# A graph layer's edge sums: turned as raw f32 and split behind the turn, and the first bias moved into a matmul

**Profile.** One profiled execution on the slowest core, in us unless ns is written; L12 is line 12 of the kernel. 1 busy time (PEld: TensorE's weight loads), 2 busy tenths in 40 slices (PEclk: granted clock), 3 DMA queues, 4 the chain that ended last, 5 costly groups with the idle time before them and its releaser, 6 DMA issues.

```text
span 1629.2 us, 37042 instructions
## 1 busy us (share of the span) xinstructions
PE 1592.4 (98%) x8289; PEld 1363.3 (84%) x8289; DVE 1462.3 (90%) x4870; ACT 1295.9 (80%) x2152; POOL 992.9 (61%) x549
## 2 busy tenths in 40 slices
PE   8999999999999999999999999999999999999994
PEld 7899888888888888888888888888888888888883
DVE  8799689999998999999899999989999988888986
ACT  3255788888888888888888888888888888888883
POOL 5337888888888888788888878888888200000000
PEclk9599999999999999999999999999999999999997
DMA  6754334545445454444545444454544323223222
GB/s 241 280 178 95 63 51 90 97 97 93 94 94 97 89 95 97 92 93 95 97 89 96 97 92 93 96 96 90 96 98 90 89 87 88 81 85 90 83 65 67
DMA packets 263536, 162.74 MB, mean 100 GB/s; under 512 B 172883, under 2 KB 230722, under 8 KB 263502
## 3 DMA queue, kind: packets, MB, share of 16 engines
q1 hardware_dynamic: 97102, 151.84, 32.1%
q0 software_dynamic: 166400, 10.51, 12.7%
HBM read 81.23 MB, written 80.19 MB: 99 GB/s over the span
## 4 chain that ended last, share of the span: by engine, by line
PE 95%; DVE 3%; DMA 1%; issue 0%; ACT 0%; SPq 0%; DVEq 0%; ACTq 0%
PE bank L619 11%; PE bank L620 11%; PE bank L621 11%; PE bank L604 6%; PE bank L578 6%; PE bank L582 6%; PE bank L580 6%; PE bank L581 6%; PE bank L579 6%; PE bank L606 6%; PE bank L605 5%; PE bank L631 5%; PE bank L513 5%; PE bank L591 4%; PE bank L492 3%; DVE h L788 2%
## 5 line engine op out<-in xcount | busy, mean ns | idle before, releaser
L459 POOL DMA_INDIRECT node_sums<-sums_out,rows_out x400 | 903.2, 2258 | 211.3 <-issue 204.4
L719 ACT ACTIVATE h<-bank,b_col 128x500 f32<-128x500 f32 x400 | 270.8, 677 | 196.0 <-PE bank L621 196.0
L1000 DVE TENSOR_TENSOR h_lo<-h,h_hi 128x500 fp32r<-128x500 f32 x400 | 270.3, 678 | 125.5 <-ACT h_hi L724 122.6
L620 PE MATMUL bank<-h_lo,w_hi 128*128 128x500 f32 x800 | 311.2, 389 | 0.0
L621 PE MATMUL bank<-h_hi,w_lo 128*128 128x500 f32 x800 | 311.2, 389 | 0.0
L619 PE MATMUL bank<-h_hi,w_hi 128*128 128x500 f32 x800 | 311.0, 389 | 0.0
L724 ACT ACTIVATE h_hi<-h 128x500 fp32r<-128x500 f32 x400 | 249.1, 623 | 16.2
L950 DVE TENSOR_SCALAR out_rows<-y_rows,mean,rstd 125x128 f32<-125x128 f32 x800 | 255.5, 374 | 1.1 <-DMA out<-out_rows 1.0
L692 ACT ACTIVATE h<-bank,b_col 128x500 f32<-128x500 f32 x400 | 247.6, 673 | 2.6 <-PE bank L582 1.8
L978 DVE TENSOR_TENSOR h_lo<-h,h_hi 128x1000 fp32r<-128x1000 f32 x200 | 240.1, 1200 | 10.1 <-ACT h_hi L709 9.7
L709 ACT ACTIVATE h_hi<-h 128x1000 fp32r<-128x1000 f32 x200 | 208.2, 1041 | 0.0
(11 more groups left out here) (105 smaller groups left out, 2942.4 us busy)
## 6 DMA issues: line engine op xcount, KB each, us to landing
x_in<-xT SPq DMA_DIRECT2D x200, 250.0 KB, 4.8
out<-out_rows SPq DMA_DIRECT2D x200, 250.0 KB
node_sums<-out_rows SPq DMA_DIRECT2D x30, 625.0 KB, 8.0
agg_in<-node_sums SPq DMA_DIRECT2D x200, 93.8 KB
edges<-edge_rows SPq DMA_DIRECT2D x50, 187.5 KB
node_sums<-sums_out,rows_out POOLq DMA_INDIRECT x400, 4.8
yT<-target_rows SPq DMA_DIRECT2D x2, 195.3 KB
w_raw<-W SPq DMA_DIRECT2D x1, 256.0 KB, 4.5
```

The costliest lines, as they stand in the source:

```text
L459: nc.gpsimd.indirect_dma_start(table, bass.IndirectOffsetOnAxis(ap=rows_out[:, b, u:u + 1], axis=0), sums_out[:, b, u, :], None, bounds_ch ...
L620: nc.tensor.matmul(o, w2_hi[:, t, cols], h1_lo[:, d, t, :], start=False, stop=False)
L719: nc.scalar.activation(h2[:, m, :], l2_ps[m][:, 0:GROUP], ACT.Silu, bias=b2_col[:, m:m + 1]).then_inc(h2_ready, 1)
L1000: nc.vector.tensor_tensor(h2_lo[:, d, m, :], h2[:, m, :], h2_hi[:, d, m, :].bitcast(F32), ALU.subtract).then_inc(h2_lo_ready, 1)
```

**Starting point.**

- measured time, median of 3: 1624.29 us (1623.43 to 1633.19)
- span of the profiled execution: 1629.2 us
- TensorE matmuls busy: 1592.4 us (98%)
- TensorE weight loads busy: 1363.3 us (84%)
- VectorE busy: 1462.3 us (90%)
- ScalarE busy: 1295.9 us (80%)
- GpSimd busy: 992.9 us (61%)
- chain that ended last: TensorE 95%, VectorE 3%, DMA 1%
- granted TensorE clock: full from the second fortieth of the span to the last but one

**Computes.**

```python
agg_edge = jax.ops.segment_sum(edge_attr, edge_index[1], num_segments=N_NODES)   # [100000, 48]
collected = jnp.concatenate([x, agg_edge], axis=1)                               # [100000, 176]
h = silu(collected @ W1 + b1)                                                    # W1 [176, 256]
h = silu(h @ W2 + b2)                                                            # W2 [256, 256]
new_u = x + (h @ W3 + b3)                                                        # W3 [256, 128]
out = layernorm(x + new_u, axis=-1)
```

**Patch.** The edge sums are no longer split before the turn. TensorE turns `agg_in` itself, in transpose mode, raw f32, a group earlier than before (s+2); 66 stationary columns are taken where 48 would do, so the 18 behind the last block come from padding that is filled with zeros. ScalarE then copies the 48 turned rows to fp32r as rows 0 to 47 of `aggT`, and VectorE subtracts that copy from the turned sums in PSUM into rows 64 to 111, the low part. Rows 48 to 63 of `aggT` hold ones; row 48 of the weights holds b1, and rows 49 to 63 zeros, so that the bias comes out of the edge matmuls, which now read 112 rows for 96. The two SiLUs of layer 1 become one of 1000 columns over two neighbouring banks, and the order of layer 1's matmuls is changed: six on x, then four on the edges. The edge sums are loaded one step earlier. GpSimd fills three buffers ahead of the setup.

```diff
-TURNED = NODES_P + 1
+TURNED = NODES_P
+AGG_PAD = 18
+TURN_COLS = EDGE_DIM + AGG_PAD
...
-        agg_in = sb("agg_in", [NODES_P, AGG_RING, NODES_J, EDGE_DIM])
-        agg_hl = sb("agg_hl", [NODES_P, 2, NODES_J, 2, EDGE_DIM], F32R)
-        aggT = sb("aggT", [2 * EDGE_DIM, 2, GROUP], F32R)
+        agg_in = sb("agg_in", [NODES_P, AGG_RING, NODES_J * EDGE_DIM + AGG_PAD])
+        aggT = sb("aggT", [128, 2, GROUP], F32R)
...
+            nc.gpsimd.memset(w1e_raw[:], 0.0).then_inc(rows_made, 1)
...
+            nc.gpsimd.memset(agg_in[:], 0.0).then_inc(ones_made, 1)
+            nc.gpsimd.memset(aggT[:].bitcast(F32), 1.0).then_inc(ones_made, 1)
...
                     pe.wait_ge(x_lo_ready, s.done(0))
-                    pe.wait_ge(aggT_ready, s.done(0))
+                    if s.has(-1):
+                        pe.wait_ge(h1_ready, s.done(-1))
+                    half = [slice(m * 128, (m + 1) * 128) for m in range(HALVES)]
                     for m in range(HALVES):
-                        cols = slice(m * 128, (m + 1) * 128)
-                        if s.has(-1):
-                            pe.wait_ge(h1_ready, s.done(-1, per=2, plus=m + 1))
                         o = l1_ps[m][:, 0:GROUP]
-                        nc.tensor.matmul(o, w1x_hi[:, cols], x_hi[:, d, :], start=True, stop=False)
-                        nc.tensor.matmul(o, w1x_hi[:, cols], x_lo[:, d, :], start=False, stop=False)
-                        nc.tensor.matmul(o, w1x_lo[:, cols], x_hi[:, d, :], start=False, stop=False)
-                        nc.tensor.matmul(o, w1e_hi[:, cols], aggT[:, d, :], start=False, stop=False)
-                        nc.tensor.matmul(o, w1e_lo[:, cols], aggT[:, d, :], start=False, stop=True)\
-                            .then_inc(l1_done, 1)
-                if s.has(1):
-
-                    d = (s.off + 1) % 2
-                    pe.wait_ge(agg_split, s.done(1))
-                    if s.has(0):
-                        pe.wait_ge(aggT_ready, s.done(0))
+                        nc.tensor.matmul(o, w1x_hi[:, half[m]], x_hi[:, d, :], start=True, stop=False)
+                        nc.tensor.matmul(o, w1x_hi[:, half[m]], x_lo[:, d, :], start=False, stop=False)
+                        nc.tensor.matmul(o, w1x_lo[:, half[m]], x_hi[:, d, :], start=False, stop=False)
+                    pe.wait_ge(agg_lo_ready, s.done(0))
+                    both = slice(0, LO_ROWS + EDGE_DIM)
+                    for m in range(HALVES):
+                        nc.tensor.matmul(l1_ps[m][:, 0:GROUP], w1e_hi[both, half[m]], aggT[both, d, :],
+                                         start=False, stop=False)
+                    for m in range(HALVES):
+                        last = nc.tensor.matmul(l1_ps[m][:, 0:GROUP], w1e_lo[both, half[m]], aggT[both, d, :],
+                                                start=False, stop=True)
+                    last.then_inc(l1_done, 1)
+                if s.has(2):
+
+                    pe.wait_ge(agg_landed[s.slot(2, AGG_RING)], s.landed(2, AGG_RING))
+                    if s.has(1):
+                        pe.wait_ge(agg_lo_ready, s.done(1))
                     for j in range(NODES_J):
-                        last = nc.tensor.matmul(
-                            aggT_ps[0:2 * EDGE_DIM, j * TURNED:(j + 1) * TURNED],
-                            agg_hl[:, d, j, :, :].rearrange("p h c -> p (h c)"),
-                            ident_r[:], start=True, stop=True)
+                        last = nc.tensor.transpose(
+                            aggT_ps[0:TURN_COLS, j * TURNED:(j + 1) * TURNED],
+                            agg_in[:, s.slot(2, AGG_RING), j * EDGE_DIM:j * EDGE_DIM + TURN_COLS],
+                            ident[0:NODES_P, 0:TURNED])
                     last.then_inc(aggT_done, 1)
...
-                    for m in range(HALVES):
-                        act.wait_ge(l1_done, s.done(0, per=2, plus=m + 1))
-                        nc.scalar.activation(h1[:, m, :], l1_ps[m][:, 0:GROUP], ACT.Silu,
-                                             bias=b1_col[:, m:m + 1]).then_inc(h1_ready, 1)
-                if s.has(1):
-
-                    d = (s.off + 1) % 2
-                    act.wait_ge(aggT_done, s.done(1))
+                    act.wait_ge(l1_done, s.done(0))
+                    nc.scalar.activation(h1[:], l1_both[:, :, 0:GROUP], ACT.Silu).then_inc(h1_ready, 1)
+                if s.has(2):
+
+                    d = s.off % 2
+                    act.wait_ge(aggT_done, s.done(2))
                     nc.scalar.activation(
-                        aggT[:, d, :].rearrange("p (j q) -> p j q", j=NODES_J),
-                        aggT_ps[0:2 * EDGE_DIM, 0:NODES_J * TURNED].rearrange("p (j q) -> p j q", j=NODES_J)
+                        aggT[0:EDGE_DIM, d, :].rearrange("p (j q) -> p j q", j=NODES_J),
+                        aggT_ps[0:EDGE_DIM, 0:NODES_J * TURNED].rearrange("p (j q) -> p j q", j=NODES_J)
                         [:, :, 0:NODES_P], ACT.Copy)\
-                        .then_inc(aggT_ready, 1)
+                        .then_inc(agg_hi_ready, 1)
...
-                if s.has(2):
-
-                    d = s.off % 2
-                    dve.wait_ge(agg_landed[s.slot(2, AGG_RING)], s.landed(2, AGG_RING))
-                    if s.has(0):
-                        dve.wait_ge(aggT_done, s.done(0))
-                    nc.vector.tensor_copy(agg_hl[:, d, :, 0, :], agg_in[:, s.slot(2, AGG_RING), :, :])\
-                        .then_inc(agg_hi_ready, 1)
...
                     dve.wait_ge(agg_hi_ready, s.done(2))
-                    nc.vector.tensor_tensor(agg_hl[:, d, :, 1, :], agg_in[:, s.slot(2, AGG_RING), :, :],
-                                            agg_hl[:, d, :, 0, :].bitcast(F32), ALU.subtract).then_inc(agg_split, 1)
+                    nc.vector.tensor_tensor(
+                        aggT[LO_ROWS:LO_ROWS + EDGE_DIM, d, :].rearrange("p (j q) -> p j q", j=NODES_J),
+                        aggT_ps[0:EDGE_DIM, 0:NODES_J * TURNED].rearrange("p (j q) -> p j q", j=NODES_J)
+                        [:, :, 0:NODES_P],
+                        aggT[0:EDGE_DIM, d, :].rearrange("p (j q) -> p j q", j=NODES_J).bitcast(F32),
+                        ALU.subtract).then_inc(agg_lo_ready, 1)
```

More of the change, by code:

```diff
@@ L57 @@
 ZERO_PARTS = 30
+WEIGHT_DMAS = 8
 ZERO_PER_FOUR = 5
 CHUNK_PARTS = {2: (0, 1), 3: (2, 3), 4: (), 5: (), 6: (4,), 7: (5,), 8: (6,), 9: (7,), 10: (8,), 11: (9,),
-               12: (), 13: (10, 11), 14: (), 15: (12, 13)}
+               12: (), 13: (10, 11), 14: (), 15: (12,)}
 PART_CHUNKS = len(CHUNK_PARTS)
@@ L126, in build_gnn @@
         ident = sb("ident", [128, 128])
-        ident_r = sb("ident_r", [NODES_P, TURNED], F32R)
         pick = sb("pick", [128, chunks + 1])
@@ L132, in build_gnn @@
         w1x_raw = sb("w1x_raw", [128, HID])
-        w1e_raw = sb("w1e_raw", [2 * EDGE_DIM, HID])
+        w1e_raw = sb("w1e_raw", [LO_ROWS + EDGE_DIM, HID])
         w2_raw = sb("w2_raw", [128, HALVES, HID])
@@ L136, in build_gnn @@
         w1x_hi, w1x_lo = sb("w1x_hi", [128, HID], F32R), sb("w1x_lo", [128, HID], F32R)
-        w1e_hi, w1e_lo = sb("w1e_hi", [2 * EDGE_DIM, HID], F32R), sb("w1e_lo", [2 * EDGE_DIM, HID], F32R)
+        w1e_hi, w1e_lo = (sb(n, [LO_ROWS + EDGE_DIM, HID], F32R) for n in ("w1e_hi", "w1e_lo"))
         w2_hi, w2_lo = sb("w2_hi", [128, HALVES, HID], F32R), sb("w2_lo", [128, HALVES, HID], F32R)
         w3_hi, w3_lo = sb("w3_hi", [128, HALVES, NODE_DIM], F32R), sb("w3_lo", [128, HALVES, NODE_DIM], F32R)
-        b1_col, b2_col = sb("b1_col", [128, HALVES]), sb("b2_col", [128, HALVES])
+        b2_col = sb("b2_col", [128, HALVES])
         silu_probe = sb("silu_probe", [128, 1])
@@ L210, in build_gnn @@
         zeros = out_rows[:].rearrange("p g j c -> p (g j c)")
-        bank = [ctx.enter_context(nc.psum_tensor(f"bank{i}", [128, 512], F32)) for i in range(8)]
+        l1_both = ctx.enter_context(nc.psum_tensor("l1_both", [128, HALVES, 512], F32))
+        bank = [l1_both[:, 0, :], l1_both[:, 1, :]]
+        bank += [ctx.enter_context(nc.psum_tensor(f"bank{i}", [128, 512], F32)) for i in range(2, 8)]
         l1_ps, l2_ps = bank[0:2], bank[2:4]
@@ L230, in build_gnn @@
         dve_setup, RANGES_DONE, ROWS_DONE, REACH_DONE = sem("dve_setup"), 5, 7, 11
-        NEED_DONE, NEEDS_READY, SETUP_DONE = 13, 14, 15
+        NEED_DONE, NEEDS_READY = 13, 14
+        rows_made, ones_made = sem("rows_made"), sem("ones_made")
         pool_setup = sem("pool_setup")
@@ L244, in build_gnn @@
         out_stored = [sem(f"out_stored{r}") for r in range(OUT_RING)]
-        agg_hi_ready, agg_split, aggT_done, aggT_ready = (
-            sem("agg_hi_ready"), sem("agg_split"), sem("aggT_done"), sem("aggT_ready"))
+        aggT_done, agg_hi_ready, agg_lo_ready = sem("aggT_done"), sem("agg_hi_ready"), sem("agg_lo_ready")
         x_hi_ready, x_lo_ready = sem("x_hi_ready"), sem("x_lo_ready")
@@ L257, in build_gnn @@
```

(51 more changed lines are left out.)

**Effect.** The kernel now needs 1.6% more time.

The changed kernel takes 1653.6 us against 1626.3 for the one before, a ratio of 1.016 (1.013 to 1.019): slower, and above the range that was given. The executions of a kernel lie in clumps some 7 us apart, as TensorE's clock stands at half for longer or shorter in the setup, and executions disturbed for much longer (one of the changed kernel, of 1745.2 us, which its median still counts) are left out of the ratio. The table of times has the clock full from the second fortieth of the span on; the first trace of the kernel before shows otherwise, a granted clock of 0.50 from 40 to 75 us.

A forecast was written before the change was run, and what follows sets the result against it. The prediction took TensorE to bound the kernel: the edge turns add 0.08 us a step, 16 us in 200 steps, and the rest lies off the path, with under 1 us ahead of the loop. It gave 1639 us, between 1616 and 1646.

The forecast's parts named there:

- TensorE is the bound, and only its time counts in the loop.: Node loop: TensorE shows no idle time worth counting, the chain of waits is 95% TensorE, so only TensorE time counts.
- The edge turns would run at the pace of the result's turns, with the data that stream and not the weight load setting it.: Four edge turns: moving f32 data set about 0.107 us each, from about 0.09; 66 stationary columns save nothing.
- The size, 16 us: Loop: four edge turns take 0.44 us, 0.08 more in a step, 16 us in 200 steps.
- The rival, transposes held up by their load and one cycle a column: Edge turns: load limits them, one column a cycle; 0.28 us, 0.08 less in a step, time 1609 us; no chance given.
- The rest lies off the path: Other engines: VectorE even, ScalarE gains some 0.2 us, both with idle time in a step; GpSimd fills under 1 us.
- The fills on GpSimd: Ahead of the loop: the fills add under 1 us.

**Why the prediction was wrong, and where it was right.**

The measured time is 1.6% longer, and the main cause is the kind of the edge turns. The four turns of a step went from fp32r matmuls to f32 transposes, 0.107 us apart for 0.077, and the loop of 200 steps became 13.5 us longer (1408.8 to 1422.3). With the turns alone put to fp32r at the new 66 columns, the loop fell to 1396.1 us. The second cause, 10.1 us, lies where the pipeline fills, and the last 3.9 us lie in the setup. The forecast was 1639 us, from 16 us more in the loop and next to nothing elsewhere; by its own terms, 1624.3 and 16, it is 1640, which changes nothing.

- **TensorE is the bound, and only its time counts in the loop.** Right. VectorE and ScalarE were re-ordered and neither made it wait in the loop. Their own loads came out otherwise than forecast, without effect on the time: VectorE, thought even, is busy for 48.5 us more, 0.24 a step, and ScalarE, thought to gain 0.2 us a step, for 18.1 us less in all.
- **The edge turns would run at the pace of the result's turns, with the data that stream and not the weight load setting it.** Right, and shown from both sides. With 96 stationary columns for 66 the load grew from 112 to 125 ns and the turn stayed at 269. With 96 moving columns for 125 the load stayed and the turn shrank by 25 ns, 2.07 cycles a column. (The wider padding made the loop 7.3 us longer all the same, in layer 2's matmuls and not in the turns; that is not explained.)
- **The size, 16 us.** Somewhat high: 0.08 us a step were forecast, 13.5 us in the loop were measured, 0.07 a step.
- **The rival, transposes held up by their load and one cycle a column.** Out by the same two runs. The Trainium skill (TensorE: Matmul & The Clock Gate, Terms) calls transpose mode four times faster for FP32. The traces here do not agree: with 128 moving columns, plain f32 matmuls of the warm-up stand 0.112 us apart and the result's transposes 0.109. What the runs show is that the mode doesn't make f32 as fast as fp32r: an edge turn takes 0.107 us as an f32 transpose and 0.062 as an fp32r matmul. How much of that is the type and how much the mode no run sets apart.
- **"The rest lies off the path", with under 1 us ahead of the loop.** This step failed, and it is what put the time above the range: the loop's 13.5 us alone would have left it inside. It was read from the loop's idle times alone, where each engine has work of other groups to do. While the pipeline fills there is none. The change put the low part of the edge sums at the end of a chain over three engines (TensorE turns, ScalarE copies, VectorE subtracts), and VectorE takes it ahead of x's low part, which layer 1 needs. TensorE waited 1.60, 2.09 and 2.14 us within 13 us, where the kernel before waited 0.77 and 0.97; its granted clock was 0.50 for 1.00 from 174 to 188 us, and 20 matmuls of layer 1 took 0.417 us each for 0.226, 3.8 us more. With x's low part taken first in those steps alone, both long waits went, the clock stayed at 1.00, and the filling took 26.8 us for 35.1; the time fell to 1640.0 to 1643.4 us from 1650.2.
- **The fills on GpSimd.** Under 1 us was forecast; VectorE's first copies took 1.47 and 1.37 us under them for 0.70 and 0.67, and the setup's first matmul behind the warm-up came 1.3 us late. With the fills moved back it came at 8.04 us for 9.42. The Trainium skill (SBUF — State Buffer, Terms) says that VectorE and GpSimd share one port pair as an exclusive lock and that the loser waits; the doubled copies agree with that, though the trace shows no lock. The other 2.6 us by which the setup ended later go by an estimate to the clock's half spell there, which varies from run to run: the two traces of the kernel before had 38 and 17 us of it and ended the setup 8.4 us apart, 0.4 us for each us at half, and the changed kernel's trace had 24, which makes 2.8 us. Another trace of the changed kernel's setup had 27 us and ended it at 169.3 us, 1.4 earlier than this estimate gives, so it is rough; and whether the fills lengthen the spell is not shown.

**What to carry to other kernels.**

Fewer stationary columns pay only where the weight load sets a matmul's pace: compare a matmul whose load was hidden behind a long one with its followers, and if both are equally long, what counts is the moving operand: its columns, and here also whether it streams as a raw f32 transpose or as an fp32r matmul. Where the load counts, the two differ: in the setup here, f32 matmuls with 125 stationary and 48 moving columns last 206 ns behind a long matmul and 272 behind one another. A change of a pipeline must be walked through its first steps as well, in each engine's order: a long chain put ahead of a short one on the same engine is free in the loop and is waited for in the filling. On TensorE such waits can be paid twice, once as idle time and once at half the clock, as they were here.

**What the runs showed of the hardware.**

- A transpose of raw f32 took 0.107 us for 125 moving columns and 0.082 for 96, about 2.05 cycles a column at 2.4 GHz. A plain matmul of raw f32 took 0.112 us for 128. An fp32r matmul against an identity of 126 columns took 0.062 us with 66 stationary columns and 0.077 with 96.
- Plain f32 matmuls with 125 stationary and only 48 moving columns stood 0.109 us apart: the weight load set the pace there, as one behind a long matmul lasted 206 ns for 272.
- Weight loads of the same 66 columns lasted 112 ns for the f32 transpose and 139 ns in fp32r; with 96 columns 125 ns and 164.
- Waits of 1.60, 2.09 and 2.14 us within 13 us, with little between them, came with the clock at half for 13.7 us. With the turns of 96 nodes and waits of the same kind it was at half for 3.4 us twice. With waits of 1.60 and 0.76 us it stayed whole.
- Widening the padding of one buffer by 30 numbers a partition left its own matmuls alone and made the loop 7.3 us longer, in layer 2's matmuls (395 ns for 388). That is not explained.
